# Identity matmuls on TensorE in the waits of the linear-attention stage

## The edit

A helper `keep_clock` streams the 16-bit identity over 512 columns into a bank of PSUM, bank 1. It is called with 45 behind the two opening waits, with 3 behind the first rows turned, with 8 ahead of the first decay sums, with 3 at each boundary of batches (between `turn_rows` and `chunk_scores`, where a wait is added that keeps bank 1 free), and in `end` with 12 and 25 in front and with 2 ahead of the second turn and of the projection.

```diff
@@ -821,6 +821,11 @@
             pe.wait_ge(gla_scaled, 1)
 
 
+            def keep_clock(count, bank=1):
+
+                for _ in range(count):
+                    pe.matmul(PS[:, bank, :].rearrange("p (a n) -> p a n", a=TB), ident16[:], ident16[:].unsqueeze(1).broadcast_to([P, TB, P]), start=True, stop=True)
+
             def turn_rows(a, first=False):
...
                 if after:
                     turn_rows(b + 1)
+                    pe.wait_ge(g_tile_act, TB * (b + 1))
+                    keep_clock(3)
                 chunk_scores(b, q, first)
...
-            def end(p, q):
+            def end(p, q, idle):
+                keep_clock(idle)
                 turn_outputs(p, q, 0)
+                keep_clock(2)
                 turn_outputs(p, q, 1)
+                keep_clock(2)
                 project_outputs(p)
 
+            keep_clock(45)
             turn_rows(0, True)
+            keep_clock(3)
             queries_keys(0, True)
             for t in range(TB):
                 keys_values(0, t)
                 if t % 2 == 0:
                     gates(0, t // 2)
+            pe.wait_ge(g_tile_act, TB)
+            keep_clock(8)
             decay_sums(0, 0)
...
-            end(B - 2, 0)
-            end(B - 1, 1)
+            end(B - 2, 0, 12)
+            end(B - 1, 1, 25)
```

## The computation

```python
# x: layer-normed rows; 4 heads, DK = 32, DV = 64
q, k, v = x @ Wq, x @ Wk, x @ Wv
gk = log_sigmoid(x @ Wgk + bgk) / 16            # one decay per token and head
# in chunks: scores * exp(decay differences), lower triangle, @ v
# plus q * exp(decay so far) @ state; state = exp(chunk decay) * state + k_decayed.T @ v
on = o * rsqrt(mean(o * o, -1) + 1e-5) * gnorm_w
o = on * (g * sigmoid(g))                        # g = x @ Wg
x = x + o.reshape(B, N, NH * DV) @ Wo
```

## Where the time went without the edit

| | |
|---|---|
| time, median of 3 (us) | 1010.85 (1009.72 to 1011.06) |
| the profiled execution's own time (us) | 1000.4 |
| span of the profile (us) | 997.6 |
| PE busy | 789.4 us, 79% |
| DVE busy | 603.4 us, 60% |
| POOL busy | 488.4 us, 49% |
| ACT busy | 463.9 us, 46% |
| mean granted TensorE clock | 0.917 |

### Profiler output for the unedited kernel

One profiled execution on the slowest core, in us unless ns is written; L12 is line 12 of the kernel. 1 busy time (PEld: TensorE's weight loads), 2 busy tenths in 40 slices (PEclk: granted clock), 3 DMA queues, 4 the chain that ended last, 5 costly groups with the idle time before them and its releaser, 6 DMA issues.

```text
span 997.6 us, 21629 instructions
## 1 busy us (share of the span) xinstructions
PE 789.4 (79%) x6818; PEld 472.0 (47%) x6818; DVE 603.4 (60%) x2099; ACT 463.9 (46%) x882; POOL 488.4 (49%) x641
## 2 busy tenths in 40 slices
PE   3489898989898989888689946888899568699900
PEld 1133333333333333336289933567677545499800
DVE  2467777777777777636644423668787747344411
ACT  0166666666666666652044423656556311144400
POOL 6156565655565655344275333556643412555074
PEclk9999999999999999897989986989989769899955
DMA  9300000000000000004023410000000002124333
GB/s 283 91 2 1 1 0 0 0 0 0 0 0 0 0 0 0 1 1 134 11 62 79 69 50 11 12 14 15 13 3 2 1 11 75 38 73 70 67 84 86
DMA packets 41434, 33.88 MB, mean 34 GB/s; under 512 B 5184, under 2 KB 36176, under 8 KB 41376
## 3 DMA queue, kind: packets, MB, share of 16 engines
q1 hardware_dynamic: 36384, 22.87, 7.9%
q0 software_dynamic: 4992, 10.23, 5.3%
HBM read 20.76 MB, written 12.32 MB: 33 GB/s over the span
## 4 chain that ended last, share of the span: by engine, by line
PE 53%; DVE 17%; issue 11%; POOL 10%; ACT 6%; DMA 2%; DVEq 1%; SPq 1%; POOLq 0%; ACTq 0%
PE PS L1443 7%; POOL work L798 5%; PE PS L1428 4%; PE PS L1436 4%; DVE masked L1706 3%; PE PS L1472 3%; PE PS L533 2%; PE PS L534 2%; PE PS L535 2%; PE PS L554 2%; PE PS L536 2%; PE PS L556 2%; PE PS L555 2%; PE PS L1400 2%; PE PS L1452 2%
## 5 line engine op out<-in xcount | busy, mean ns | idle before, releaser
L1706 DVE CUSTOM_DVE_ANT_0 masked<-PS,later 128x384 f32<-128x384 f32 (+3 forms) x512 | 238.4, 489 | 102.1 <-PE PS L1428 98.2
L1618 ACT ACTIVATE PR<-PS 128x1024 f32<-128x1024 f32 (+3 forms) x256 | 178.2, 709 | 104.2 <-PE PS L1436 102.5
L1428 PE MATMUL PS<-KQ 24*128 24x384 f16 (+3 forms) x512 | 130.8, 316 | 25.1 <-DVE QA L1706 15.6
L1862 POOL TENSOR_SCALAR_AFFINE_SELECT PR<-PR 128x512 f32<-128x512 f32 x128 | 82.1, 641 | 123.4 <-ACT PR L1618 123.4
L791 POOL DMA_INDIRECT work<-rows_x,source_i x92 | 87.2, 948 | 106.0 <-DVE source_i L741 51.4
L751 DVE SCALAR_TENSOR_TENSOR HL<-PS,HH 128x512 f16<-128x512 f32 x92 | 63.6, 692 | 83.0 <-ACT HH L593 83.0
L1443 PE MATMUL PS<-PR,VP 128*32 128x512 f32 (+3 forms) x1024 | 98.3, 456 | 1.7 <-POOL PR L1862 1.7
L593 ACT ACTIVATE HH<-PS 128x512 f16<-128x512 f32 x92 | 54.9, 597 | 84.2 <-PE PS L536 84.2
L798 POOL DMA_INDIRECT work<-sorted_y,place_i x64 | 61.8, 966 | 63.4 <-DMA sorted_y<-work 47.4
L1436 PE MATMUL PS<-KQ 32*128 32x256 f16 (+3 forms) x512 | 80.1, 311 | 1.2 <-ACT PR L1618 1.1
L1428 PEld LDWEIGHTS PS<-KQ 24*128 24x128 f16 x512 | 38.8, 91 | 79.8 <-DVE QA L1706 76.6
(11 more groups left out here) (245 smaller groups left out, 1777.7 us busy)
## 6 DMA issues: line engine op xcount, KB each, us to landing
sorted_y<-work SPq DMA_DIRECT2D x22, 256.0 KB, 2.4
rows_x<-XH SPq DMA_DIRECT2D x16, 256.0 KB, 2.5
X<-in_x SPq DMA_DIRECT2D x8, 256.0 KB, 5.1
XH<-in_w SPq DMA_DIRECT2D x1, 2048.0 KB
out<-X SPq DMA_DIRECT2D x8, 256.0 KB, 2.3
work<-rows_x,source_i POOLq DMA_INDIRECT x92
work<-sorted_y,place_i POOLq DMA_INDIRECT x64, 2.5
ropecc<-in_rope_cos SPq DMA_DIRECT2D x1, 512.0 KB, 4.2
```

The source lines that it names most:

```text
L1428: pe.matmul(PS[:, MX0 + m % 2, 0:n], KQ[r, g, 1, k * P:(k + 1) * P], KQ[r, g, 0, 0:n], start=True, stop=True).then_inc(mx_ready, 1)
L1618: nc.scalar.activation(PR[:, k % 2, 2 * p:2 * p + 2, 0:n], PS[:, SC0 + 2 * p:SC0 + 2 * p + 2, 0:n], ACT.Exp, scale=SCALE).then_inc(exp_don ...
L1706: nc.vector.tensor_tensor_reduce(out=masked[:, m % 2, 0:n], in0=PS[:, MX0 + m % 2, 0:n], in1=later[:, T - n:T], scale=-1.0, scalar=BIG, op ...
L1862: nc.gpsimd.affine_select(out=pr, in_=pr, compare_op=ALU.is_ge, fill=0.0, base=0, pattern=[[0, HG], [1, P]], channel_multiplier=-1).then_i ...
```

## On the chip

Run time went up by 1.2%.

| | before | after |
|---|---|---|
| median, 20 runs each (us) | 1001.52 (997.26 to 1012.63) | 1016.84 (1006.87 to 1022.39) |
| ratio of after to before, 95% interval | | 1.0118 (1.0088 to 1.0148) |
| the profiled execution's own time (us) | 1000.4 | 1017.57 |
| span of the profile (us) | 997.6 | 1015.8 |
| PE busy (us) | 789.4 | 825.1 |

The kernel is 1.2% slower by the ratio. The kernel before shows two groups of times: 33 of its 51 executions in this study took 996.64 to 1005.28 us and 18 took 1008.82 to 1016.69 us. The three times known before the change, 1009.72 to 1011.06 us, lie in the upper group. The two groups are also why the loss has no single size: the medians lie 15.3 us apart, the means (1004.6 and 1016.3 us, worked out from the 20 times of each) 11.7 us, and the two profiled executions 18.2 us, as that of before is one of the lower group.

The account below looks back on a forecast made before the run. TensorE mostly waits for the others, so the path runs through whatever wait ends last. Front 5.5 us lost less 2.5 gained at the end: +3, less 1 for a dip: about +2, so 1012.9 us, range 1006.5 to 1018.

Parts of the forecast that it names:

- The sum behind it: Whole kernel: front 5.5 us lost less 2.5 gained at the end, less 1 for a dip that may go: about +2.
- The front: First rows of the linear attention: 45 matmuls turn them at about 610 us instead of 600; 4 to 8 us lost, 5.5 likeliest.
- 10 less 2.3 less 1 to 4: Front: rows 10 us late; full clock gives back about 2.3 us up to the keys, 1 to 4 up to the second batch.
- The boundaries and the middle: Between batches 3 matmuls (0.6 us) fit into waits; mid-stage clock dips follow a wait left unfilled: 0, give or take 3 us.
- The end: Last turns and projections: about 1 us gained, 1.6 lost by the 25, about 3 gained after; 2.5 us gained in sum.
- the first projection would gain 1 us: End: the first 12 matmuls end about 4 us before the next turn; that projection gains perhaps 1 us less small delays.
- The second: End, behind the 25: turns and projection gain about 3 us; a projection takes 3.79 us against 1.95 at full clock.
- the 25 did run past their wait: End: the 25 matmuls take about 5.2 us in a wait of 3.65, so 1.6 us is lost.

## Review

### Why the prediction held the time, and where its sum went wrong

The forecast was 1012.9 us with a range of 1006.5 to 1018 and slower as the likeliest side; the kernel took 1016.84 us, 1.18% over before by the ratio. The sum behind it was +2 us, and the medians lie 15.3 us apart. So the side was right and the size was not. That the time lay in the range is luck: the forecast stood on 1010.85 us, the median of three executions of the upper group, where the median of 20 is 1001.52 us. A base 9.3 us too high made up for most of a change 13 us too small; +2 us on 1001.52 would have been 1003.5 us, under the range.

**The front: 45 matmuls stand behind a wait that ends too late to be filled, and delay the first rows by 10 us.** Right. It put the turn at 610 us and it came at 610.39. The keys of batch 0 were 7.5 us later relative to the first rows (14.38 against 6.89 us), where the forecast had 10 less 2.3; up to the outputs of batch 0 the front lost 6.2 us (5.5 forecast, in a range of 4 to 8; its terms, 10 less 2.3 less 1 to 4, give 3.7 to 6.7). Leaving the 45 out brought the front to 40.2 us, 7.3 less than with them, and the kernel to 1007.64 us; placing the same 45 in the idle time ahead of the wait also gave 40.2 us and 1008.76 us. The Trainium skill, in "TensorE: Matmul & The Clock Gate", Part 1, says that the warm-up is a matter of time and not of a number of matmuls. No run here varies the number of matmuls over one time; what the trace shows is that TensorE started at 598.1 us and the granted clock rose from 0.50 to 1.00 between 602 and 604 us. The rest of the 45 ran at full clock and only held up the rows.

**The boundaries and the middle: nothing, give or take 3 us.** The middle got 3.0 us longer in the trace of the changed kernel, at the edge of that. (The middle lasts from the outputs of batch 0 to those of batch 7.) The clock fell during the 32 matmuls of a batch's own outputs in four batches, two more than before. The length of the middle goes with that count in all eight traces, of the kernel before, the changed one and six variants: 150.84 to 151.89 us where it fell in two, 152.90 to 153.12 us where it fell in three, 154.73 us with four. The matmuls at the boundaries are not shown to be the cost: with all of them in place and only the 45 left out it fell in two and the middle took 150.84 us, 0.9 less than before, while with the 45 alone added, and none at the boundaries, it fell in three and the middle took 152.90 us.

**The end, where the outputs of the last two batches are turned and projected: 2.5 us gained.** 1.2 were. That the first projection would gain 1 us was the mis-sized term: it took 3.73 us, against 3.79 before, because the clock fell anyway at about 808 us, behind the 4.32 us wait that follows the 12 matmuls. In the three other traces that keep the matmuls of the end it took 2.49 to 2.69 us, and the end gained 2.2 to 2.4 us, so the term is right for those executions and missed in this one. The second took 2.05 us instead of 3.79, as forecast, and the 25 did run past their wait.

**The step that failed: the sum stopped at the end of the stage.** It has no term for the second mixture of experts, which so counts as unchanged. There the turning and gating of the rows took 25.41 us instead of 16.24, +9.2 us, the largest single term. TensorE had come in at full clock, finished the mixture's own 12 identity matmuls sooner, and stood idle 2.37 us instead of 1.60; the clock then fell to 0.50 and stayed there for 24 us, of which TensorE was busy for 23.6. That the half clock behind this wait is the cause of the 9 us was shown by putting 20 identity matmuls there instead of 12: the wait was 0.64 us, the stretch took 16.25 us and the changed kernel 1005.71 us, 11 us under its median without them, though 2 of 12 executions still took 1013 and 1016 us. With the same 20 in the kernel before it took 1001.70 us, and none of 12 executions took over 1005.45 us, where 9 of 23 beside them took over 1009. The Trainium skill warns of this in "TensorE: Matmul & The Clock Gate", section "HAM oscillation — how this bites in real kernels": waits between short bursts of matmuls bring the clock down again and again. The trace agrees that the clock comes down behind waits, but not on their length: the page's case has waits of 3 to 5 us, and here it fell behind one of 2.37 us, and in the middle behind 2.37, 1.29, 1.30 and 1.29 us. The measured ones count for this kernel.

The main cause of the measured 1.2% is therefore two losses: 6.2 us in the front by the 45 matmuls on the path, and 9.2 us by the half clock at the start of the second mixture. By the medians, leaving the 45 out takes 9.2 us off the changed kernel, and filling the wait of the second mixture 11.1 us. The kernel before very likely has the second loss already in about a third of its executions (18 of 51), and the changed kernel in nearly all, so the ratio is smaller than the sum of the traces (+18.2 us). For this share there is the recorded clock and no trace: where it is on record, the long executions of the kernel before have a mean granted clock of 0.899 to 0.912 and most short ones 0.915 to 0.922, and of the changed kernel's 20 only one, 1006.87 us at 0.929, lies about 10 us under the median.

What stays open is why the clock falls there so much more often after the change. The matmuls of the end would explain it, since they keep the clock full and so make the wait 2.37 us in every execution; but with them left out it fell just as well (25.09 us, median 1016.10 us), and with only the 45 added it fell in the profiled execution. At this place it fell behind a wait of 2.05, 2.27 or 2.37 us (five kernels) and stayed full behind one of 0 to 1.60 us (three), and the length of the wait hangs on when the clock comes back during the 12 matmuls. But the length of one wait does not decide it: in the middle of the stage it fell behind 1.29 us in the changed kernel, and with the 45 left out it stayed full behind 2.37 us:

```profile
655.88 3.79 PE L918 MATMUL PS<-XH,VP 128*128 128x64 f32 x32 [2.37 <-DVE VP L1184]
```

What else decides, and what sets the moment at which the clock comes back, was not tried.

### What to carry to other kernels

Identity matmuls keep the clock only if they stand where TensorE would idle in program order: look at the semaphore that ends the wait, not at the length of the idle time, and put them ahead of that wait. Count them by the time left until the data is there, since each of them behind that moment is paid in full (45 of them held the first rows up by 10 us). Ahead of the wait the 45 cost nothing but ended 7.19 us too early to help; a count that reaches up to the rows was not tried. And follow the clock past the stage that is edited: a faster end can lengthen the next wait (1.60 us before, 2.37 after), and a clock that falls behind it can cost more (9.2 us) than the stage gained (1.2 us).

### What the runs showed of the hardware

- TensorE stayed at half clock for about 24 us while it was busy for 23.6 of them, turning rows and multiplying 8 columns at a time, and came back to 1.00 while the 13 identity matmuls of 512 columns behind them ran (852 to 856 us). The mixture's own single identity matmul per batch did not bring it back. Entered at full clock, the same work kept it: 1.00 over the 16.24 us before.
- The length of the last wait alone does not tell whether the clock falls: it fell behind 1.29 us and stayed full behind 2.37 us in the same kind of work.
- The 12 or 20 identity matmuls ahead of that stretch took 2.75 and 4.48 us; with the 8 more the stretch took 16.25 us instead of 25.41.
- The kernel before has two groups of times, 997 to 1005 and 1009 to 1017 us; with that one wait filled, none of 12 executions was in the upper one.
